# A fused mixer and mixture-of-experts kernel: 13 and 15 routed tiles in place of 14 and 14, and three moves inside a mixer step

### Which function is being tuned?

```python
def mixer(x):                      # per sequence, gates from x itself
    it = sigmoid(x @ Wi.T + bi)
    rt = sigmoid(x @ Wr.T + br)
    at = exp(-8.0 * softplus(cap_lambda) * rt)
    gx = sqrt(1.0 - at ** 2) * (it * x)
    return scan(lambda h, a, g: a * h + g, at, gx)     # over the tokens of a sequence

def experts(x):                    # E = 32, K = 4, H = 128, I = 96
    scores = sigmoid(x @ gate_w.T)
    ids = top_k(scores + e_bias, K)
    w = scores[ids] / sum(scores[ids])
    return sum_k w_k * ((silu(x @ w1[id_k]) * (x @ w3[id_k])) @ w2[id_k])

x = x + layernorm(mixer(layernorm(x)))
x = x + layernorm(experts(layernorm(x)))
```

### Which lines change?

The halves route 13 and 15 tiles (TH) instead of 14 each, so that three tiles of the first half and one of the second are dense; all that went by TH takes the half's own value, and the last group, now with three routed tiles, is summed as two tiles and one. The unrolled slots of the loops (FIXED) go from 24 in each half to 20 and 24. In a mixer step ScalarE does the scores of group e and the norm of group c ahead of the tanh of zr; TensorE does the zr product of group a right behind the turning of its xn, ahead of the turning of hT and of the mixed rows; VectorE squares at after the statistics of the mixed rows, and for groups 2 to 5 finds and casts the rows to scatter to (rows_cast) one step later, ahead of the choice of the next group. The weights of the combination (weights) are spread differently over the second half's unrolled slots.

```diff
--- before.py
+++ after.py
@@ -30,15 +30,17 @@
     GH = G // HALVES
 
     TP = TILES // HALVES
-    TH = TP - GT // 2
-    DENSE = [h * TP + TH + i for h in range(HALVES) for i in range(GT // 2)]
+    TH = [TP - 3, TP - 1]
+
+    LEFT = [slice(0, TP - TH[0]), slice(TP - TH[0], GT)]
     GC = GT * P
     SEQ = T
     REGION = TP * P + P
     MAX_BLOCKS = ys[0].shape[0] // P
-    FIXED = TH * K // 2 - BODY
+
+    FIXED = [(n * K // 2 // BODY - 1) * BODY for n in TH]
     EX = E + 1
-    assert C == P and GC % SEQ == 0 and FIXED % BODY == 0 and EX <= P
+    assert C == P and GC % SEQ == 0 and EX <= P
 
     x_rows = x.rearrange("b t c -> (b t) c").rearrange("(n p) c -> p n c", p=P)
     out_rows = out.rearrange("b t c -> (b t) c").rearrange("(n p) c -> p n c", p=P)
...
@@ -218,7 +222,7 @@
 
         def routed(g):
 
-            return GT // 2 if g % GH == GH - 1 else GT
+            return TH[half(g)] - (GH - 1) * GT if g % GH == GH - 1 else GT
 
         def gathered(g):
 
...
@@ -410,9 +414,10 @@
 
                 if h:
                     for k in range(K):
-                        gather(h, TP + TH - 2, k, s_yk[G - 1])
+                        for j in range((G - 1) * GT, TP + TH[h] - 1):
+                            gather(h, j, k, s_yk[G - 1])
                     for k in range(K):
-                        gather(h, TP + TH - 1, k, s_three if k < K - 1 else s_fourth)
+                        gather(h, TP + TH[h] - 1, k, s_three if k < K - 1 else s_fourth)
 
         @block.scalar
         def _(act):
@@ -485,19 +490,19 @@
                 act.wait_ge(pe_x2T, g + 1)
                 ge(act, pe_logit, g)
                 if routed(g) < GT:
-                    act.copy(xd[:, half(g) * 2 * P:(half(g) + 1) * 2 * P], ps_x2T[:, 2 * P:])
+                    act.copy(xd[:, LEFT[half(g)].start * P:LEFT[half(g)].stop * P], ps_x2T[:, routed(g) * P:])
                 act.copy(xn2T[:], ps_x2T[:]).then_inc(a_x2T, 1)
 
             def step(s):
                 a, b, c, e = s + 1, s, s - 1, s - 2
                 if real(c):
                     std_h(c)
-                if real(b):
-                    gate_r(b)
                 if real(e) and e > 0:
                     score(e)
                 if real(c):
                     norm_h(c)
+                if real(b):
+                    gate_r(b)
                 if real(b):
                     factor(b)
                     gate_i(b)
...
@@ -591,8 +596,8 @@
                 n = K
                 if g < G - 1:
                     act.wait_ge(s_yk[g], 16 * routed(g) * K)
-                elif j == 0:
-                    act.wait_ge(s_yk[g], 16 * K)
+                elif j < routed(g) - 1:
+                    act.wait_ge(s_yk[g], 16 * (routed(g) - 1) * K)
                 else:
 
                     n = K - 1
...
@@ -611,16 +616,17 @@
             def norm_last(g, n, pair):
 
                 act.wait_ge(c_shift, n + 1)
-                for j in (2 * pair, 2 * pair + 1):
+                end = min(2 * pair + 2, routed(g))
+                for j in range(2 * pair, end):
                     t = g * GT + j
                     ins = act.activation(gathered(g)[:, j, 0, :], gathered(g)[:, j, 0, :], ACT.Identity,
                                          bias=shift3[:, t:t + 1], scale=rstd3[:, t:t + 1])
-                if 2 * pair + 2 == routed(g):
+                if end == routed(g):
                     ins.then_inc(a_last, 1)
 
             def between(e):
 
-                if e < TH:
+                if e < TH[0]:
                     weighted(e // GT, e % GT)
                 if e in (14, 15, 17, 18):
                     weighted(GH, [14, 15, 17, 18].index(e))
@@ -654,7 +660,8 @@
             for j in range(routed(7)):
                 weighted(7, j)
             root_last(4)
-            norm_last(7, 4, 0)
+            for n in range(2):
+                norm_last(7, 4, n)
 
         @block.vector
         def _(dve):
@@ -714,11 +721,11 @@
 
             def scores_of(e):
 
-                n, to = half(e), slice(half(e) * GT // 2, (half(e) + 1) * GT // 2)
-                dve.tensor_scalar(share[:, to, :], th_all[:, e * GT + GT // 2:(e + 1) * GT, :], 0.5, 0.5, ALU.mult,
+                n, to = half(e), LEFT[half(e)]
+                dve.tensor_scalar(share[:, to, :], th_all[:, e * GT + routed(e):(e + 1) * GT, :], 0.5, 0.5, ALU.mult,
                                   ALU.add).then_inc(v_comb, 1)
                 dve.wait_ge(v_comb, 2 * n + 1)
-                dve.tensor_tensor(comb[:, to, :], share[:, to, :], mask[:, GT // 2:, :], ALU.mult).then_inc(v_comb, 1)
+                dve.tensor_tensor(comb[:, to, :], share[:, to, :], mask[:, routed(e):, :], ALU.mult).then_inc(v_comb, 1)
 
             def stats_x(g):
                 dve.wait_ge(s_x[g], 16)
@@ -824,22 +831,24 @@
                     spread_h(c)
                     inverse_h(c)
                     shift_h(c)
+                if e in LATE:
+
+                    rows_cast(e - 1)
                 if real(e):
                     best(e)
                     take_out(e)
                     chosen(e)
                 if real(c):
                     add_h(c)
-                if real(b):
-                    square(b)
-                if real(c):
                     stats_1(c)
                     spread_1(c)
                 if real(b):
+                    square(b)
                     gate(b)
                 if real(e):
                     rows(e)
-                    rows_cast(e)
+                    if e + 1 not in LATE:
+                        rows_cast(e)
                     if routed(e) < GT:
                         scores_of(e)
                 if real(b):
...
@@ -1081,8 +1090,8 @@
                 if h:
                     if t < 6:
                         packed_rows(1, t + 1)
-                    elif t < 21:
-                        weights(t + 5)
+                    elif t < 17:
+                        weights(t + 1)
                     else:
                         weights(2 * t - 16)
                         weights(2 * t - 15)
@@ -1112,12 +1121,12 @@
             for h in range(HALVES):
                 if h:
                     most.append(steps_value(dve, 1))
-                for t in range(FIXED):
+                for t in range(FIXED[h]):
                     if h and 3 <= t < 3 + BODY:
                         wait_apart(dve, s_ys[0][t - 3], most[0] * 16 + 48)
                     slot(h, t, max(0, (t - 7) // BODY + 1), t % BODY, stages(t))
                     aside(h, t)
-                with dve.Fori(FIXED // BODY - 1, most[h] + 2) as q:
+                with dve.Fori(FIXED[h] // BODY - 1, most[h] + 2) as q:
                     for i in range(BODY):
                         slot(h, q * BODY + BODY + i, q + (i + 1) // BODY, i, stages())
                 for t in range(3):
@@ -1211,8 +1220,8 @@
             ins.then_inc(d_up, 1)
             dve.wait_ge(d_up, PIECES + E // QUAD + 2)
             for h in range(HALVES):
-                rest = x_sb[:, h * TP + TH:h * TP + TP, :]
-                ins = dve.tensor_tensor(rest, acc[:, 2 * h:2 * h + 2, :], rest, ALU.add)
+                rest = x_sb[:, h * TP + TH[h]:h * TP + TP, :]
+                ins = dve.tensor_tensor(rest, acc[:, LEFT[h], :], rest, ALU.add)
             ins.then_inc(c_fin, 1)
             add_last(4)
             add_last(5)
@@ -1220,32 +1229,32 @@
                 sums(6, n)
             inverse_last(3)
 
-            rows = gathered(7)
+            rows, n = gathered(7), routed(7) - 1
             done = 3 * (G - 1)
             dve.wait_ge(a_first, G)
-            dve.scalar_tensor_tensor(out=rows[:, 0, 0:2, :], in0=rows[:, 0, 0:2, :], scalar=1.0, in1=rows[:, 0, 2:4, :],
+            dve.scalar_tensor_tensor(out=rows[:, 0:n, 0:2, :], in0=rows[:, 0:n, 0:2, :], scalar=1.0, in1=rows[:, 0:n, 2:4, :],
                                      op0=ALU.mult, op1=ALU.add).then_inc(c_sum, 1)
             dve.wait_ge(c_sum, done + 1)
-            dve.scalar_tensor_tensor(out=rows[:, 0, 0, :], in0=rows[:, 0, 0, :], scalar=1.0, in1=rows[:, 0, 1, :],
+            dve.scalar_tensor_tensor(out=rows[:, 0:n, 0, :], in0=rows[:, 0:n, 0, :], scalar=1.0, in1=rows[:, 0:n, 1, :],
                                      op0=ALU.mult, op1=ALU.add).then_inc(c_sum, 1)
             add_last(6)
             dve.wait_ge(c_sum, done + 2)
             dve.wait_ge(c_ve, G)
-            dve.bn_stats(st3[:, 0, :], rows[:, 0, 0, :]).then_inc(c_sum, 1)
+            bn(lambda j: rows[:, j, 0, :], st3, n).then_inc(c_sum, 1)
             dve.wait_ge(c_sum, done + 3)
-            dve.bn_aggr(mv3[:, TP + TH - 2, :], st3[:, 0, :])
+            aggregate(st3, mv3[:, TP + TH[1] - 1 - n:, :], n)
             dve.wait_ge(a_first, G + 1)
             for k in (1, 2):
-                dve.scalar_tensor_tensor(out=rows[:, 1, 0, :], in0=rows[:, 1, k, :], scalar=1.0, in1=rows[:, 1, 0, :],
```

(44 more changed lines are left out.)

### What did one profiled run look like?

One profiled execution on the slowest core, in us unless ns is written; L12 is line 12 of the kernel. 1 busy time (PEld: TensorE's weight loads), 2 busy tenths in 40 slices (PEclk: granted clock), 3 DMA queues, 4 the chain that ended last, 5 costly groups with the idle time before them and its releaser, 6 DMA issues.

```text
span 358.6 us, 6323 instructions
## 1 busy us (share of the span) xinstructions
PE 270.5 (75%) x1358; PEld 200.2 (56%) x1359; DVE 249.4 (70%) x928; ACT 219.1 (61%) x543; POOL 249.8 (70%) x288
## 2 busy tenths in 40 slices
PE   4585275674683579999999899999999999988000
PEld 3153044353352369899888698889965555543000
DVE  3888569769769727688544478894465888869734
ACT  6845854854853555566556455565556676868753
POOL 3496778788777777777760177777777777777770
PEclk9966655556655558999999999999999999999655
DMA  4999998920111145777765589987641121114531
GB/s 106 317 297 286 276 264 277 283 82 30 45 52 52 51 125 155 213 205 219 219 209 162 135 229 253 278 224 204 175 132 51 51 60 44 52 52 110 139 94 45
DMA packets 85979, 56.07 MB, mean 156 GB/s; under 512 B 8352, under 2 KB 82368, under 8 KB 85952
## 3 DMA queue, kind: packets, MB, share of 16 engines
q1 hardware_dynamic: 58112, 31.11, 32.0%
q0 software_dynamic: 7168, 14.69, 13.9%
q10 hardware_dynamic: 20672, 9.97, 9.9%
HBM read 25.86 MB, written 29.88 MB: 155 GB/s over the span
## 4 chain that ended last, share of the span: by engine, by line
PE 44%; DVE 19%; POOL 15%; issue 9%; ACT 7%; DMA 4%; SPq 2%; ACTq 1%; POOLq 0%
POOL yk L397 15%; PE bank L1430 14%; PE bank L1455 9%; PE bank L1439 5%; PE bank L1425 5%; PE bank L1304 4%; PE bank L1335 2%; DVE hT L814 2%; PE bank L1321 2%; DMA xb<-xs_dram 2%; DVE st L663 2%; ACT yk L602 2%; DVE left L690 1%; PE bank L1328 1%; DVE x_sb L761 1%
## 5 line engine op out<-in xcount | busy, mean ns | idle before, releaser
L397 POOL DMA_INDIRECT yk<-ys_dram,row_ys x112 | 109.1, 974 | 52.3 <-issue 34.1
L385 POOL DMA_INDIRECT xs_dram<-xn_all,row_xs x112 | 112.2, 1002 | 35.8 <-issue 33.6
L1430 PE MATMUL bank<-w,xbT 128*128 x304 | 64.5, 336 | 1.0 <-ACT xbT L564 1.0
L1013 DVE TENSOR_TENSOR act_a<-silu,bank 128x192 f32<-128x192 f32 x76 | 26.8, 353 | 37.4 <-ACT silu L567 34.1
L1430 PEld LDWEIGHTS bank<-w,xbT 128*128 128x128 f32 x304 | 49.1, 195 | 1.6 <-issue 1.2
L1455 PE MATMUL bank<-w2s,aT 96*128 x304 | 48.2, 281 | 0.1
L564 ACT COPY xbT<-bank 128x256 f32<-128x256 f32 x76 | 28.2, 373 | 30.7 <-PE bank L1425 27.7
L1455 PEld LDWEIGHTS bank<-w2s,aT 96*128 96x128 f32 x304 | 39.8, 191 | 2.2 <-issue 1.7
L567 ACT ACTIVATE silu<-bank 128x192 f32<-128x192 f32 x76 | 25.2, 331 | 23.2 <-PE bank L1430 22.7
L602 ACT ACTIVATE yk<-yk,wt_all 128x128 f32<-128x128 f32 x111 | 34.7, 389 | 3.7 <-DMA yk<-ys_dram,row_ys 3.7
L1022 DVE COPY yb<-bank 128x256 f32<-128x256 f32 x76 | 32.0, 422 | 6.2 <-PE bank L1455 5.7
(11 more groups left out here) (210 smaller groups left out, 509.5 us busy)
## 6 DMA issues: line engine op xcount, KB each, us to landing
xb<-xs_dram SPq DMA_DIRECT2D x152, 64.0 KB
ys_dram<-yb ACTq DMA_DIRECT2D x76, 128.0 KB
ys_dram<-zeros SPq DMA_DIRECT2D x2, 2560.0 KB, 15.4
xs_dram<-zeros SPq DMA_DIRECT2D x2, 2048.0 KB, 14.6
x_sb<-in_L_attn_x_dram SPq DMA_DIRECT2D x8, 256.0 KB, 5.9
xs_dram<-xn_all,row_xs POOLq DMA_INDIRECT x112, 2.8
yk<-ys_dram,row_ys POOLq DMA_INDIRECT x112, 2.5
w2s<-in_L_ffn_w_dram SPq DMA_DIRECT2D x1, 1536.0 KB, 15.4
```

The source lines that it names most:

```text
L385: pool.indirect_dma_start(out=xs[h], out_offset=bass.IndirectOffsetOnAxis(ap=row_xs[:, j, k:k + 1], axis=0), in_=xn2_all[:, j, :], in_offs ...
L397: pool.indirect_dma_start(out=yk[h][:, j - h * TP, k, :], out_offset=None, in_=ys[h], in_offset=bass.IndirectOffsetOnAxis(ap=row_ys[:, j, ...
L1013: dve.tensor_tensor(act_a[:, o, :, :], silu[:, o, :, :], ps_gu[o][:, 0:4 * I].rearrange("t (b w i) -> t b w i", b=2, w=2)[:, :, 1, :], ALU ...
L1430: ins = pe.matmul(ps_gu[o][:, b * 2 * I:(b + 1) * 2 * I].rearrange("t (w a i) -> t w a i", w=2, a=1), xbT[:, o, b, :], w13[:, :, bass.ds(e ...
```

### How fast was the old version?

| what | value |
|---|---|
| time, median of 3 runs | 360.77 us (358.36 to 361.52) |
| the profiled execution | 360.5 us, span 358.6 us |
| mean granted TensorE clock | 0.823 |
| PE busy | 270.5 us (75%) |
| POOL busy | 249.8 us (70%) |
| DVE busy | 249.4 us (70%) |
| ACT busy | 219.1 us (61%) |
| 112 scatters (L385), 112 gathers (L397) | 112.2 us and 109.1 us busy |

### Faster or slower?

The kernel now needs 0.77% more time.

| what | before | after |
|---|---|---|
| time, median (30 runs each) | 360.51 us | 363.16 us |
| lowest to highest | 358.36 to 363.00 us | 360.64 to 365.68 us |
| profiled execution, its span | 360.5 us, 358.6 us | 364.8 us, 362.8 us |

The change made the kernel 0.8% slower: the ratio is 1.0077, with an interval of 1.0059 to 1.0095. The profiled execution of after lies 1.6 us above its median and that of before at its median, so the two traces differ by more (4.2 us in span) than the times (2.65 us, the difference of the medians).

A forecast was written before the change was run, and what follows sets the result against it. The prediction took GpSimd's gathers, 1.25 us apart, to set the pace in the routed part. It summed 360.8 - 1.5 (behind the loops) - 1.5 (mixer) = 357.8 us, range 353.6 to 361.0.

The forecast's parts named there:

- the second half ends where it did: Second expert half: its end stays put, and its gathers start at its stores, about 8 us sooner.
- the halves would swap ten and nine steps: Expert loops: steps of four slots go from ten then nine to nine then ten with 13 and 15 tiles.
- the time this frees at the first half's end: First expert half: ends four slots sooner, 6.7 us at most.
- the gathers would no longer run back to back: GpSimd: first half asks for 52 gathers, done at 264 us; second half's start at its stores, about 8 us sooner.
- both of ScalarE's waits: Dense stage: ScalarE's 2.44 us before weighting group 5 and 1.29 us before group 6 go; -3 us.
- The stretch behind the loops: Gathers, dense stage and last group's weighting after the expert loops: net about -1.5 us.
- its own terms (-3, +1.2 and +0.6): Behind the loops: ScalarE waits gone -3 us, four more rows weighted +1.2, wider sums and norm some +0.6.
- The last group's weighting: Tail: the last group weights four more rows behind group 6, +1.2 us.
- zr and ScalarE's chain before it: Mixer step: ScalarE's chain from score to xnT copy sets the step; -0.2 us in each of seven, -1.5 us.
- The route to a slower time that was named: Both halves need ten steps of four: 6.7 us more on TensorE, about 364 us; chance given for slower 0.10.

The follow-up runs named there:

- both repairs: Changed kernel with the norm of groups 6 and 7 moved from GpSimd to VectorE and the weights spread over 28 unrolled slots: 357.95 us, ratio to before 0.9890.

### Why was the prediction wrong?

357.8 us were forecast, with a range up to 361.0; 363.16 were measured. The main cause of the slower time is the start of the second expert half. The first half ended 8.4 us sooner (last slot at 188.78 in place of 197.16 us), and the last of GpSimd's 112 scatters, on which the second half's rows wait, started 2.3 us later, at 188.6 in place of 186.3 us. TensorE's first transposes of the second half then followed the last slot of the first after 6.29 us in place of 3.59: 2.7 us. With the norms of two groups taken out of GpSimd's scatter stream the last scatter started at 183.0 us, that distance fell to 3.42 us, and the time by 2.7 us, to 360.47.

- The step that failed is "the second half ends where it did". It took the second half to end at the same time although the first ended sooner and the second got four slots more, so it needed the second half to follow the first at once. Its products ended 5.1 us later (first dense product at 268.31 in place of 263.25 us). The split moves four scatters from one half to the other and leaves their sum, so it takes nothing off the end of the stream. The trace of the kernel before had this bound in view: last scatter issued at 186.3 us, the second half's first transposes at 200.8 us. A change that pulls the first half's end forward by some 8 us had to be held against it, and was not.
- The mixer moves share in it, which the forecast did not see either: with them GpSimd waits longer for the first rows to scatter to (first scatter at 34.2 in place of 32.7 us). With the split alone, in the old order of the mixer step, the last scatter started at 185.7 us, TensorE's transposes came after 3.48 us, and the kernel took 361.38 us. It is the two parts together that make the scatters late.
- The second omission is the schedule of the weights, seen in the diff and not costed. Seven slots with two parts on VectorE took 2.0 us each and not 1.54, +2.4 us from slot 6 to slot 36. With one part for each slot in four more unrolled slots that stretch went back from 52.70 to 50.10 us and the time fell by 1.9 us, to 361.25. The two omissions together are 4.6 us by the single runs and 5.2 us by the run with both repairs.
- A third cost is TensorE's lower clock in the first slots of the second half, 1.6 us in the two traces. It stands in every trace but that of the kernel before, also where the halves have 14 and 14 tiles, and its cause stays open.
- That the halves would swap ten and nine steps was right, and so was the time this frees at the first half's end: 6.3 us, where 6.7 at most were forecast.
- That the gathers would no longer run back to back, and that both of ScalarE's waits (2.44 and 1.29 us) would go, was right. The stretch behind the loops became 0.9 us shorter. The forecast had 1.5, though its own terms (-3, +1.2 and +0.6) add up to 1.2. The last group's weighting took 11 operations, 3.31 us, in place of 7, 2.14 us, as forecast.
- The mixer: the forecast was that zr and ScalarE's chain before it would become the limit and leave 1.5 us. In the step looked at this is so (TensorE idles 3.12 us for the xnT copy, then does zr, then turns hT, which was there 0.5 us earlier). The size is not settled. The first slot came 2.1 us sooner than in the trace of before, but it came 1.1 us sooner with the split alone as well, which has the old order; over all traces it lies at 128.9 to 130.1 us in the new order and at 130.0 and 131.1 us in the old, about 1 us apart. With the mixer moves alone the time fell by 0.8 us.
- The route to a slower time that was named (ten steps in both halves, about 364 us) did not happen; that the time came near its number is chance. The chance of 0.10 was that of this one route; the bound that broke the sum was not among the rivals.

The expectations of the runs were too simple too: the split alone was to cost 3 us and cost 0.95. The mixer moves and the split made -0.8 and +0.95 us alone and +2.7 together, since only together do they bring the first half's end and the last scatter to the same time.

Both repairs in, the kernel took 357.95 us in the median (356.6 by the ratio), near the forecast of 357.8. So the sum lacked the two costs; that it comes so near is partly luck, as in that trace the first slot came 2.2 us sooner (1.5 forecast), the part behind the loops was 0.8 us shorter (1.5 forecast), and the change of halves still cost 1.4 us, of which the forecast had nothing.

### What carries over to other kernels?

When a stage is made to end sooner, list everything the next stage waits for and the time at which each of these is ready, not only the one that came last before; the second latest is the new bound. Moving work between two halves of a serial queue does not shorten the queue: take something out of it, and look whether anything delays its start. And when unrolled slots carry side work, add up the side engine's time for each slot: two parts of 0.68 us beside 0.77 us of its own come to 2.1 us and cannot fit in a slot of 1.54 us.

### What did the runs show of the hardware?

A scatter and a gather of 128 rows each hold GpSimd for 0.96 and 0.94 us in the median, with 0.30 us between two. Single ones are longer, up to 1.5 us for a scatter, so the 112 scatters of after took 112.9 us and the 33.6 us between them: 146.5 us; in the chain of after, the data of the last scatter take another 2.29 us from its issue at 188.62 us. The Trainium skill, Perfetto Trace Analysis, section "DMA Instruction — SWDGE (GPSIMD)", says that the profiler's time of such an instruction is the writing of its descriptors and does not include the end of the data movement. The traces agree with it: 0.94 us shown, 2.5 us in the median from issue to landing of a gather.

The norm of 128x128 costs GpSimd 4.40 us for four tiles between the scatters, 3.13 us for four tiles ahead of them (in the trace of after, at 9.9 us), and VectorE 1.12 us for four. The Trainium skill, Trainium Architecture — The Big Picture, section "The five engines, in one table", puts GpSimd at 2 times slower for such work; here it was 3.9 and 2.8 times, and the measurement decides.

TensorE's clock fell to the lower level (1.2 GHz, gate products of 1.49 us in place of 0.81) at the change of halves in seven of eight traces, one for each kernel, with an idle time of 2.91 us and also without one: with the norms off GpSimd TensorE had no wait for rows there, and its first two slots still took 1.63 and 1.49 us. In the trace of the kernel before all slots there were at full clock. TensorE's busy share does not tell the two apart: around the change of halves (196 to 206 us) it was busy 8.32 of 10 us before, at a granted clock of 1.00, and 8.31 of 10 us with the mixer moves alone, at 0.85. Why it falls in one trace and not in the other was not settled; with the norms off GpSimd it is worth 1.4 us (14.03 against 12.64 us).

A wait of SyncE, which loads the rows ahead, reaches TensorE only in part: where it waited 1.2 or 4.4 us for the scatters TensorE did not wait for rows at all, where it waited 5.9 us TensorE waited 0.8 us, and where it waited 9.2 us TensorE waited 3.2 us.
